# More x tiles ahead of the first weight, another order of blocks and evictions, and three u buffers

**Profiler page.** How to read it: one execution, slowest core, us unless ns; L and a number is a source line. 1 busy time by engine, 2 the same in 40 slices (tenths; PEclk the granted TensorE clock), 3 DMA queues, 4 the chain that set the end, 5 groups by cost and what they waited for, 6 DMA issues and landing times.

```text
span 83.3 us, 2116 instructions
## 1 busy us (share of the span) xinstructions
PE 72.5 (87%) x358; PEld 58.6 (70%) x358; DVE 47.9 (57%) x138; ACT 34.0 (41%) x101; POOL 20.8 (25%) x59
## 2 busy tenths in 40 slices
PE   3889999959915999989999999999999989999900
PEld 1138989949904788858888888888888858888600
DVE  3487767760299844795547945355975885550000
ACT  5100478896944006820228422026918520222020
POOL 6448711436336589201900000000000000000000
PEclk9999999999999579999999999999999999999995
DMA  0699997999999300699343345243424454234413
GB/s 0 195 341 343 379 343 231 270 397 385 416 417 376 140 10 10 181 279 339 88 121 78 80 103 125 68 108 81 103 66 111 112 127 107 50 98 138 119 32 108
DMA packets 7874, 14.74 MB, mean 177 GB/s; under 512 B 1648, under 2 KB 1840, under 8 KB 7856
## 3 DMA queue, kind: packets, MB, share of 16 engines
q1 hardware_dynamic: 7280, 13.12, 49.9%
q0 software_dynamic: 288, 1.05, 4.0%
q10 hardware_dynamic: 288, 0.39, 1.3%
HBM read 9.84 MB, written 4.72 MB: 175 GB/s over the span
## 4 chain that ended last, share of the span: by engine, by line
PE 64%; DMA 11%; issue 7%; ACTq 4%; ACT 3%; SPq 3%; DVE 3%; DVEq 0%
PE z_ps L649 19%; PE z_ps L650 18%; PE z_ps L654 17%; PE u_ps L615 9%; DMA x_all<-x 8%; DMA head_sb<-head 3%; ACT z_tile L379 2%; ACTq L383 2%; SPq L237 2%; ACTq L180 1%; SPq L235 1%; ACTq L171 1%; ACT u_raw L406 1%; ACT u_hi L413 0%; DVE blocks L200 0%
## 5 line engine op out<-in xcount | busy, mean ns | idle before, releaser
L649 PE MATMUL z_ps<-w_hi,u_hi 128*128 (+1 forms) x72 | 29.2, 405 | 1.6 <-ACT u_hi L413 0.9
L650 PE MATMUL z_ps<-w_lo,u_hi 128*128 (+1 forms) x72 | 28.8, 399 | 0.0
L379 ACT COPY z_tile<-z_ps 128x512 f32<-128x512 f32 x18 | 10.5, 584 | 32.9 <-PE z_ps L654 32.9
L615 PE MATMUL u_ps<-blocks,x_all 128*128 128x128 f32 x124 | 16.7, 296 | 3.3 <-issue 2.1
L654 PE MATMUL z_ps<-w_hi,u_lo 128*128 (+1 forms) x72 | 19.3, 389 | 0.0
L615 PEld LDWEIGHTS u_ps<-blocks,x_all 128*128 128x128 f32 x124 | 15.7, 208 | 4.8 <-issue 2.6
L649 PEld LDWEIGHTS z_ps<-w_hi,u_hi 128*128 128x128 f32 x72 | 14.0, 195 | 5.5 <-issue 1.5
L650 PEld LDWEIGHTS z_ps<-w_lo,u_hi 128*128 128x128 f32 x72 | 14.0, 195 | 2.9
L654 PEld LDWEIGHTS z_ps<-w_hi,u_lo 128*128 128x128 f32 x72 | 13.5, 188 | 2.8
L520 DVE CAST u_hi<-u_raw 128x512 fp32r x17 | 7.4, 433 | 14.1 <-PE z_ps L654 8.7
L500 DVE TENSOR_TENSOR w_lo<-w_raw,w_hi (+1 forms) x20 | 13.1, 709 | 3.4 <-ACT w_hi L371 2.1
(11 more groups left out here) (63 smaller groups left out, 15.5 us busy)
## 6 DMA issues: line engine op xcount, KB each, us to landing
out<-z_tile SPq DMA_DIRECT2D x66, 64.0 KB, 1.6
x_all<-x SPq DMA_DIRECT2D x16, 256.0 KB, 5.2
w_raw<-w SPq DMA_DIRECT2D x6, 512.0 KB, 6.8
w_raw<-w SPq DMA_DIRECT2D x4, 256.0 KB, 5.4
w_raw<-w POOLq DMA_DIRECT2D x2, 512.0 KB, 5.4
out<-z_tile ACTq DMA_DIRECT2D x6, 64.0 KB, 1.9
tab_sb<-tab SPq DMA_DIRECT2D x1, 272.0 KB, 3.1
eye_sb<-eye SPq DMA_DIRECT2D x1, 64.0 KB, 4.8
```

Of the source, the lines that this page charges most:

```text
L379: nc.scalar.copy(z_tile[:, t % Z_RING, :], z_ps[t % 2][:]).then_inc(z_copied, 1)
L615: last = nc.tensor.matmul(result[:, c * P:(c + 1) * P], x_all[:, n, c * P:(c + 1) * P], blocks[:, n, :])
L649: nc.tensor.matmul(z_ps[t % 2][:], u_hi[:, u, of], chunk_of(w_hi, k, c), start=(c == 0), stop=False)
L650: nc.tensor.matmul(z_ps[t % 2][:], u_hi[:, u, of], chunk_of(w_lo, k, c), start=False, stop=False)
```

**Starting point.**

- median of 3 runs: 84.74 us (84.2 to 85.42)
- profiled execution: 85.05 us, span 83.3 us
- TensorE busy: 72.5 us (87%)
- VectorE busy: 47.9 us (57%)
- ScalarE busy: 34.0 us (41%)
- GpSimd busy: 20.8 us (25%)
- DMA: 14.74 MB, mean 177 GB/s

**Task.**

```python
def reference(x, itok_B_3_7, itok_B_0_15, L0_cond_weight, L1_cond_weights):
    # x (64, 32, 512), L0 weight (8, 512, 512), L1 weights (16, 32, 32), all f32
    w = L0_cond_weight[itok_B_3_7]                  # adapter of each batch
    x = x + jnp.einsum('bsi,boi->bso', x, w)
    W = L1_cond_weights[itok_B_0_15]                # condition of each batch
    return x + jnp.einsum('bct,bcd->bdt', x, W)
```

**Patch.** Three more x tiles (10 to 12) are queued ahead of the first weight. GpSimd makes all of its seven blocks first, and VectorE all of its own, ahead of any eviction or low part. VectorE evicts tile 11 besides 13. ScalarE takes the first weight's high parts after tiles 9 (one), 10 (two) and 12 (one). ScalarE's half of the last natural tile, eviction and high part, goes chunk by chunk, each chunk in a PSUM bank of its own, and the first product waits for it by chunk. There are three buffers for the split u tiles instead of two, and one more warm-up matmul at the start, one more after the counts, and two after the last mix.

```diff
-U_RING = 2
+U_RING = 3
-WARM_UP, AFTER_COUNTS = 5, 3
+WARM_UP, AFTER_COUNTS, AT_END = 6, 4, 2
-TO_DVE = (13,)
+TO_DVE = (11, 13)
-BY_POOL = (0, 1, 4, 7, 10, 13, 14)
+BY_POOL = (0, 1, 4, 6, 9, 11, 13)
-POOL_FIRST = 5
+POOL_FIRST = 7
-HI_AFTER = (7, 9, 11, 12)
+HI_AFTER = {9: 1, 10: 3, 12: 4}
...
+        def last_bank(c):
+
+            return (u_ps[LAST % U_BANKS], slots_ps, z_ps[1], z_ps[1])[c]
...
-            for n in range(6, 10):
+            for n in range(6, 13):
                 load_x(n)
             sp.wait_ge(used_ready, 1)
...
-            for n in range(10, NAT):
+            for n in range(13, NAT):
                 load_x(n)
...
+            made = 0
             for n in TO_ACT:
                 out_of_psum(n)
-                if n in HI_AFTER:
-                    hi_first(HI_AFTER.index(n))
+                while made < HI_AFTER.get(n, 0):
+                    hi_first(made)
+                    made += 1
...
-            act.wait_ge(u_half_ready, 1)
-            for j in range(SLOTS):
-                last = nc.scalar.copy(u_raw[:, halves(0), bass.ds(at[j], CH)],
-                                      by_chunk(u_ps[LAST % U_BANKS][:])[:, halves(0), j * CH:(j + 1) * CH])
-            last.then_inc(half_moved, 1)
...
-            nc.scalar.copy(by_chunk(u_hi[:, 0, :])[:, halves(0)], u_raw[:, halves(0), 0:P]).then_inc(u_hi_first, 1)
+            for c in range(CHUNKS // 2):
+                act.wait_ge(u_chunk_ready, c + 1)
+                for j in range(SLOTS):
+                    last = nc.scalar.copy(u_raw[:, c, bass.ds(at[j], CH)],
+                                          by_chunk(last_bank(c)[:])[:, c, j * CH:(j + 1) * CH])
+                last.then_inc(chunk_moved, 1)
+                if c == 0:
+                    act.wait_ge(raw_end_zeroed, 1)
+                    act.wait_ge(dve_moved, len(TO_DVE))
+                    act.wait_ge(act_moved, len(TO_ACT))
+                act.wait_ge(chunk_moved, c + 1)
+                nc.scalar.copy(u_hi[:, 0, c * P:(c + 1) * P], u_raw[:, c, 0:P]).then_inc(u_hi_chunk, 1)
...
-            for n in (3, 5, 6, 8, 9, 11):
+            for n in BY_DVE[2:]:
                 block(n)
+            out_of_psum(11)
             lo_first(0)
-            block(12)
+            lo_first(1)
             out_of_psum(13)
-            lo_first(1)
-            block(15)
-            for c in range(2, CHUNKS):
-                lo_first(c)
+            lo_first(2)
+            lo_first(3)
...
-                pe.wait_ge(u_hi_first, 1) if t == 0 else pe.wait_ge(u_hi_ready, t + 1)
+                if t > 0:
+                    pe.wait_ge(u_hi_ready, t + 1)
...
+                    if t == 0 and c < CHUNKS // 2:
+                        pe.wait_ge(u_hi_chunk, c + 1)
...
             for n in range(NAT):
+                if n == LAST:
+                    pe.wait_ge(meta_ready, 1)
                 mix(n)
                 if n == 0:
                     rows()
-            pe.wait_ge(meta_ready, 1)
+            for _ in range(AT_END):
+                nc.tensor.matmul(rows_ps[:], zeros[:, 0:P], zeros[:])
```

More of the change, by code:

```diff
@@ L134, in build @@
         dve_block = sem("dve_block")
-        u_half_ready = sem("u_half_ready")
-        half_moved = sem("half_moved")
-        u_hi_first = sem("u_hi_first")
+        u_chunk_ready = sem("u_chunk_ready")
+        chunk_moved = sem("chunk_moved")
+        u_hi_chunk = sem("u_hi_chunk")
         zeros_set = sem("zeros_set")
@@ L565, in _ @@
             v.tensor_copy(high[:, halves(1)], raw[:, halves(1)]).then_inc(u_hi_ready, 1)
-            dve.wait_ge(half_moved, 1)
-            dve.wait_ge(u_hi_first, 1)
+            dve.wait_ge(chunk_moved, CHUNKS // 2)
+            dve.wait_ge(u_hi_chunk, CHUNKS // 2)
             dve.wait_ge(u_hi_ready, 1)
@@ L613, in mix @@
                 for c in range(CHUNKS):
-                    result = z_ps[1] if n == LAST and c >= CHUNKS // 2 else u_ps[n % U_BANKS]
+                    result = last_bank(c) if n == LAST else u_ps[n % U_BANKS]
                     last = nc.tensor.matmul(result[:, c * P:(c + 1) * P],
                                             x_all[:, n, c * P:(c + 1) * P], blocks[:, n, :])
-                    if n == LAST and c == CHUNKS // 2 - 1:
-                        last.then_inc(u_half_ready, 1)
+                    if n == LAST and c < CHUNKS // 2:
+                        last.then_inc(u_chunk_ready, 1)
                 last.then_inc(u_ready, 1)
```

**Outcome.** The kernel now needs 3.0% less time.

The changed kernel takes 82.16 us (median of 4 runs, 81.91 to 82.34); the kernel before, run beside it, 84.62 us (4 runs, 84.2 to 85.42). The ratio is 0.9696, with a 95% interval of 0.9617 to 0.9775: faster, by 2.5 us. The profiled execution took 82.31 us with a span of 80.5 us, 2.8 us less than before.

The account below looks back on a forecast made before the run. The prediction took TensorE as the bound from the first product on. Its terms, 2.4 + 1.6 - 0.3 - 1.0 + 0.6, gave 3.3 us of gain and so 81.4 us, range 80.2 to 83.1.

Parts of the forecast that it names:

- This part of the forecast: Mixes before the products: waits for x and for tile 15's block go, so the mixes end near 23.2 us.
- a delay of 2.2 us: First weight's load behind three more x tiles at about 0.36 MB/us: last chunk near 20.0 us instead of 17.79.
- the first product's gain at 2.4 us: Start of the first product: near 24.9 us instead of 27.28, by a count of ScalarE's and VectorE's work.
- 1.6 us for the first product at full clock: First product: 2.72 us at full clock instead of 4.3 at clock 0.51, as the idle stretch ahead shrinks.
- 0.6 for the third u buffer: Products: the third buffer removes waits, the 0.37 us at the fourth product and one more like it.
- 0.3 and 1.0 us: Losses: the first product's second chunk some 0.3 us late; the fourth product, on a new weight, waiting about 1 us more.
- VectorE's 6.9 us: VectorE's need from the second tile's split to the fourth's, so that only part of the clock gain counts.
- The forecast's rival: Weight ends later on crowded ScalarE than the mixes gain, clock low for two products: 86.5 us; slower by over 2%, 0.02.

Follow-up runs that it names:

- the kernel before with both parts: Kernel before plus x tiles 10 to 12 ahead of the first weight and all blocks first on GpSimd and VectorE: 82.9 us, ratio 0.9833.

**Why the prediction was right in direction and 0.8 us too low.**

The forecast was 81.4 us, 3.3 below the kernel before; measured were 82.16 us, 2.46 below the kernel before beside it, inside the stated range of 80.2 to 83.1.

**Main cause of the gain: TensorE's mixes of the natural tiles no longer wait, and the first product starts 3.33 us earlier** (23.95 against 27.28 us). Putting the block of tile 15 back to its late place alone cost 1.6 us in the median (83.77 us) and 1.1 us in the profiled span; putting only the three x tiles back behind the weight cost 0.88 us (83.04 us). The same two ideas added to the kernel before brought 1.65 us (82.9 against 84.55 us; by the ratio 1.7% of the 3.0% of the whole change). What the rest of the change gives, 0.8 to 1.1 us by the same figures, was not separated. This part of the forecast was right in kind.

**The weight's delay was mis-sized, and it did not hold the first product.** The forecast took three tiles of 256 KB at a full queue's rate as a delay of 2.2 us for the weight up to its last chunk, and put the first product's gain at 2.4 us; it measured 3.33. In the changed kernel's trace the last chunk was ready to be rounded at 17.9 us instead of 18.3. That pair of traces flatters the change: over the traces of this case the last chunk's identity is added from 16.88 to 17.79 us in the three kernels with ten x tiles ahead of the weight (mean 17.31) and from 17.48 to 18.44 us in the five with thirteen (mean 17.99), so the three tiles cost it about 0.7 us. The first chunk's comes at 13.60 to 14.23 and at 15.16 to 16.50 us (means 13.96 and 15.93), so that one was set back by 2.0 us, nearly as forecast. The last chunk caught up, as the transfer engines ran fuller: 229 and 244 GB/s at 12 to 16 us before, 380 and 372 after. With only the three tiles put back behind the weight it was 243 and 282 GB/s again, and the split holds over all traces: 229 to 294 GB/s in the three kernels with ten tiles ahead, 372 to 396 in the five with thirteen. Why the rate is low with ten tiles ahead stays open. And what the first product waited for last was VectorE's low parts, behind two evictions: with the two filling matmuls after the mixes left out, the last chunk came 0.84 us later than in the changed kernel and the first product 0.35 us earlier.

**The step that failed is what follows the first product.** The forecast had TensorE as the bound from the first product on. It gave 1.6 us for the first product at full clock, 0.6 for the third u buffer, and took off 0.3 and 1.0 us: 0.9 us more gain after the first start. Measured were 0.67 us of loss (3.33 at the first product's start, 2.66 at the last copy). That the clock would stay full was right: it was 1.00 in the first product, where it had been 0.51 at 27.2 to 30.2 us. The two filling matmuls were not what did it, as it was 1.00 without them too. But the saving went into waiting: in the changed kernel TensorE waits 0.98 us ahead of the second product, where the forecast had no wait, and 0.75 us ahead of the fourth, both for VectorE. That it is VectorE, and not a coincidence of this trace, two runs show. In the kernel before with seven filling matmuls that held its clock full, the fourth product started 10.21 us after the first, against 10.13 with the clock at half; it took 84.43 us against 84.55, where 1.4 us less would have been due if TensorE were the bound. (The time says less than the trace: the kernel before had a lowered mean clock in seven of 13 executions only, and those took 85.28 us in the median, the other six 84.20. Up to about 1 us for the clock in the time is not excluded.) The changed kernel without VectorE's test for a new weight at the second tile, 0.9 us less idling ahead of the second split, took 80.98 us, 1.18 below the changed kernel. The forecast had named VectorE's 6.9 us from the second tile's split to the fourth's and charged 1.0 us for it. It left out the 1.59 us on registers and branches ahead of the second split, and counted a clock gain that the same chain took up.

The Trainium skill's page "TensorE: Matmul & The Clock Gate", section "Architectural detail: the array is 16× 32×32, not 1× 128×128", says that VectorE takes its instructions strictly in order. The trace agrees: the fourth tile's split starts at 33.80 us, as the last of the four low parts of the new weight ends (31.38 + 2.50 = 33.88).

**The third buffer had nothing to remove at the fourth product.** In the kernel before the fourth tile's split began at 36.73 us with no idle time ahead of it, at the end of the low parts of the new weight (34.32 + 2.50 = 36.82 us): VectorE was busy, and no buffer was waited for.

```profile
36.73 0.42 DVE L520 CAST u_hi<-u_raw 128x512 fp32r x1
```

After, it starts in the same way. The waits at new weights, 0.37 and 0.32 us with two buffers, are 0.75 and 0.57 us with three. The buffer was not run alone, so a small effect elsewhere stays open.

The two errors, 0.9 us too little at the first product and 1.6 us too much behind it, partly cancel, and that the time came within 0.8 us is luck to this extent. The forecast's rival, a late weight and a long low clock with 86.5 us, did not come about: the weight's last chunk was not the bound, and the clock was full.

**What to carry to other kernels.**

When a stage is brought forward, ask at its end which engine sets the pace of the next few steps and count that engine's register and branch work as time; a faster first step of another engine is worth little there. Before charging a load for the loads put ahead of it, read the GB/s of the stretch, and ask whether the load is on the path at all: where the transfer engines run well below their best rate, as here, part of the delay is made good. Read such a delay from more than one trace, as kernels with the same order of loads differed by up to 1.3 us here. Work that needs only early data (here the blocks) should stand ahead of work that waits, on an engine that goes in order.

**What the runs showed of the hardware.**

- VectorE's time on registers and branches between two instructions is large: 1.59 us between the low part of the first u tile and the split of the second, with sequencer pieces of 0.18 to 0.31 us each in the chain; without one load of a value and its branch it was 0.69 us.
- TensorE's granted clock stayed at 1.00 over an idle stretch of 0.95 us ahead of the first product (the changed kernel without fillers), of 1.40 us ahead of the last mix (with the block of tile 15 late) and of 1.86 us ahead of the first product (the kernel before with the x order and all blocks first, no fillers). In the kernel before it was 1.00 at 26.0 to 26.4 us and 0.50 at 27 to 28 us, after 2.14 us of idling, eight matmuls and 0.88 us more of idling. It does not fall there in every execution: the mean clock was 0.959 to 0.980 in 14 of 26 executions of that kernel and 0.994 to 1.0 in the other 12.
- Loads of x and weights ran at 413 GB/s over 18.4 to 23.2 us in the kernel after. The Trainium skill's page "DMA: Bandwidth & Descriptors", section "Where 436 GB/s comes from", puts the ceiling of the SBUF side at about 435 GB/s, with which the trace agrees, and the limit of the HBM side for one core at about 358, which this stretch exceeds; the measurement decides.
- Executions spread differently from kernel to kernel: 81.91 to 82.34 us in the changed kernel (4 runs), 83.16 to 84.36 with the block of tile 15 late (10 runs), 83.13 to 86.47 in the kernel before (13 runs). An early block is not enough for a small spread, as the kernel before with both parts had 82.48 to 84.63 (4 runs). Why wasn't tested.
